# Expert down products with a split 64-row tile first, full slot transposes, and silu on the gate alone

### What is the reference?

```python
h = tok(x)                                  # patch embedding, 4 images x 256 tokens x 192
h = h + attn(layernorm(h))                  # 12 heads of 64
y = layernorm(h).reshape(1024, 192)
probs = softmax(y @ Wr); topk_p, topk_i = top_k(probs, 2); topk_p /= topk_p.sum(-1)
order = argsort(-score, axis=1)[:, :320]    # each of 8 experts takes at most 320 tokens
dispatch = y[order]                         # 8 x 320 x 192
gate = silu(einsum('ech,ehi->eci', dispatch, w1))     # 768 inner columns
up = einsum('ech,ehi->eci', dispatch, w3)
expert_out = einsum('eci,eih->ech', gate * up, w2) * weight
routed = zeros.at[order].add(expert_out)
out = h + routed + silu(y @ s1) * (y @ s3) @ s2
```

### What was edited?

The 64-row tile of each expert is padded with zero rows, so that every transpose has 128 rows. The tiles of the down product are taken in the order 64-row tile, first, second; the 64-row tile is computed as two halves of 96 output columns, one on PSUM partitions 0 to 63 and one on 64 to 127 of the same bank, of which ScalarE copies the first and VectorE the second. The gate and the up product have semaphores of their own: silu waits for the gate's, the multiply for silu and the up's. VectorE's sixth piece of the next weights' low part moves behind the low part of the slots and the copy of the half tile.

```diff
+            nc.gpsimd.memset(xd[CT[2]:P, :, 2, :], 0.0).then_inc(xd_padded, 1)
...
+        YE_ORDER = (2, 0, 1)
...
-                for s, rows in enumerate(CT):
-                    pool.wait_ge(ye_copied, 3 * e + s + 1)
+                for i, s in enumerate(YE_ORDER):
+                    rows = CT[s]
+                    pool.wait_ge(ye_copied, 3 * e + i + 1)
+                    if rows < P:
+                        pool.wait_ge(ye_half_copied, e + 1)
...
-                    t = product(bank[:, pair + half, 0:w], weights[:, :, at:at + P], x_hi[:, :, cols], x_lo[:, :, cols])
-                t.then_inc(gu_done, 1)
+                    product(bank[:, pair + half, 0:w], weights[:, :, at:at + P], x_hi[:, :, cols],
+                            x_lo[:, :, cols]).then_inc(up_done if half else gate_done, 1)
...
-                    for s, rows in enumerate(CT):
-                        t = nc.tensor.transpose(bank[:, c, s * P:s * P + rows], xd[0:rows, par, s, c * P:(c + 1) * P],
-                                                ident[0:rows, 0:rows])
+                    for s in range(len(CT)):
+                        t = nc.tensor.transpose(bank[:, c, s * P:(s + 1) * P], xd[:, par, s, c * P:(c + 1) * P], ident[:])
...
-                for s, rows in enumerate(CT):
-
-                    if not (isinstance(e, int) and 3 * e + s < 2):
-                        pe.wait_ge(ye_copied, 3 * e + s - 1)
+                for i, s in enumerate(YE_ORDER):
+                    rows = CT[s]
+
+                    if not (isinstance(e, int) and 3 * e + i < 2):
+                        pe.wait_ge(ye_copied, 3 * e + i - 1)
+                    if i == 2:
+                        pe.wait_ge(ye_half_copied, e + 1)
+                    bk = 2 + (3 * par + i) % 2
                     for m in range(FM):
-                        t = mm(bank[0:rows, 2 + (3 * par + s) % 2, 0:D], he[:, m, s * P:s * P + rows], w2e[:, par, m],
-                               start=(m == 0), stop=(m == FM - 1))
+                        if rows == P:
+                            t = mm(bank[:, bk, 0:D], he[:, m, s * P:(s + 1) * P], w2e[:, par, m],
+                                   start=(m == 0), stop=(m == FM - 1))
+                        else:
+                            for half in range(2):
+                                t = mm(bank[half * rows:(half + 1) * rows, bk, 0:D // 2], he[:, m, s * P:s * P + rows],
+                                       w2e[:, par, m, half * (D // 2):(half + 1) * (D // 2)],
+                                       start=(m == 0), stop=(m == FM - 1))
                     t.then_inc(ye_done, 1)
...
-                sc.wait_ge(gu_done, n + 1)
+                sc.wait_ge(gate_done, n + 1)
...
                 vec.wait_ge(gate_ready, n + 1)
+                vec.wait_ge(up_done, n + 1)
...
+            def other_half(e, par, stored):
+
+                if stored is not None:
+                    vec.wait_ge(added[par], stored)
+                vec.wait_ge(ye_done, 3 * e + 1)
+                ts(ye[0:CT[2], par, 2, D // 2:D], bank[CT[2]:2 * CT[2], 2 + (3 * par) % 2, 0:D // 2], wn[0:CT[2], par, 2, 0:1], None,
+                   ALU.mult).then_inc(ye_half_copied, 1)
...
                 for m in range(FM):
                     mul_hidden(len(MSTEPS) + FM * e + m, m, he[:, m], CAP)
-                    if splits:
+                    if splits and m < FM - 1:
                         next_lo(e, par, m)
                 if not (isinstance(e, int) and e == EXPERTS - 1):
                     rest_slots(e + 1, 1 - par, added_before)
+                other_half(e, par, stored)
+                if splits:
+                    next_lo(e, par, FM - 1)
```

More of the change, by code:

```diff
@@ L260, in vit_tower @@
         late_zeroed = sem("late_zeroed")
+        xd_padded = sem("xd_padded")
         sct_done = sem("sct_done")
@@ L269, in vit_tower @@
         slot_ready = sem("slot_ready")
-        gu_done = sem("gu_done")
+        gate_done = sem("gate_done")
+        up_done = sem("up_done")
         gate_ready = sem("gate_ready")
@@ L277, in vit_tower @@
         ye_copied = sem("ye_copied")
+        ye_half_copied = sem("ye_half_copied")
         ys_done = sem("ys_done")
@@ L483, in next_hi @@
                 pool.wait_ge(raw_in[1 - par], 16 * landed)
-                pool.wait_ge(gu_done, len(MSTEPS) + FM * e + FM)
+                pool.wait_ge(up_done, len(MSTEPS) + FM * e + FM)
                 pool.sem_inc(reg_waited, 1)
@@ L853, in shared_part @@
                 at = half * FF + m * P
-                t = product(bank[:, up_bank(n) if half else gate_bank(n), :], ws[:, :, at:at + P], x2_hi[:, :, cols], x2_lo[:, :, cols])
-                if half:
-                    t.then_inc(gu_done, 1)
+                product(bank[:, up_bank(n) if half else gate_bank(n), :], ws[:, :, at:at + P], x2_hi[:, :, cols],
+                        x2_lo[:, :, cols]).then_inc(up_done if half else gate_done, 1)
             def shared_hidden(n):
@@ L984, in expert @@
                 pe.wait_ge(hid_ready, len(MSTEPS) + FM * e + FM)
-                for s, rows in enumerate(CT):
-                    if not (isinstance(e, int) and 3 * e + s < 2):
-                        pe.wait_ge(ye_copied, 3 * e + s - 1)
-                    for m in range(FM):
-                        t = mm(bank[0:rows, 2 + (3 * par + s) % 2, 0:D], he[:, m, s * P:s * P + rows], w2e[:, par, m],
-                               start=(m == 0), stop=(m == FM - 1))
+                for i, s in enumerate(YE_ORDER):
[5 more added lines that the diff above has]
+                    bk = 2 + (3 * par + i) % 2
+                    for m in range(FM):
+                        if rows == P:
[6 more added lines that the diff above has]
+                                       start=(m == 0), stop=(m == FM - 1))
                     t.then_inc(ye_done, 1)
+            pe.wait_ge(xd_padded, 1)
             turn_slots(0, 0, first=True)
@@ L1212, in copy_out @@
                     sc.wait_ge(added[par], stored)
-                for s, rows in enumerate(CT):
-                    sc.wait_ge(ye_done, 3 * e + s + 1)
-                    fn(ye[0:rows, par, s], bank[0:rows, 2 + (3 * par + s) % 2, 0:D], ACT.Copy,
+                for i, s in enumerate(YE_ORDER):
+                    rows = CT[s]
+                    sc.wait_ge(ye_done, 3 * e + i + 1)
+                    cols = D if rows == P else D // 2
+                    fn(ye[0:rows, par, s, 0:cols], bank[0:rows, 2 + (3 * par + i) % 2, 0:cols], ACT.Copy,
                        scale=wn[0:rows, par, s, 0:1]).then_inc(ye_copied, 1)
@@ L1627, in next_lo, with expert @@
                         x.then_inc(raw_split, 1)
-            def expert(e, par, added_before=None, splits=True):
+            def other_half(e, par, stored):
[4 more added lines that the diff above has]
+                   ALU.mult).then_inc(ye_half_copied, 1)
+            def expert(e, par, added_before=None, splits=True, stored=None):
                 if not (isinstance(e, int) and e == 0):
@@ L1644, in _ @@
             with vec.Fori(1, EXPERTS // 2 - 1) as ee:
[L1645 to L1648, removed]
+                expert(2 * ee, 0, 48 * ee, stored=48 * ee)
+                expert(2 * ee + 1, 1, 48 * (ee + 1), stored=48 * ee)
+            expert(EXPERTS - 2, 0, 48 * (EXPERTS // 2 - 1), stored=48 * (EXPERTS // 2 - 1))
+            expert(EXPERTS - 1, 1, splits=False, stored=48 * (EXPERTS // 2 - 1))
 def _interp(n_in, n_out):
```

### What did one profiled run look like?

One profiled execution on the slowest core, in us unless ns is written; L12 is line 12 of the kernel. 1 busy time (PEld: TensorE's weight loads), 2 busy tenths in 40 slices (PEclk: granted clock), 3 DMA queues, 4 the chain that ended last, 5 costly groups with the idle time before them and its releaser, 6 DMA issues.

```text
span 410.6 us, 7120 instructions
## 1 busy us (share of the span) xinstructions
PE 374.0 (91%) x2471; PEld 311.9 (76%) x2471; DVE 237.7 (58%) x683; ACT 173.8 (42%) x463; POOL 144.7 (35%) x129
## 2 busy tenths in 40 slices
PE   0996896999999999999799999999999999999985
PEld 0654665867877787787587777989989999899884
DVE  2600556888497578658947799524366474484420
ACT  1162135577578757848735431012223232232221
POOL 7777101234355234000003035502453533634214
PEclk9996699699999999999999999999999999999999
DMA  8970000000446200000000011258425627433012
GB/s 191 346 288 5 2 1 2 1 2 10 121 163 234 86 0 0 0 2 1 2 0 2 1 46 70 91 158 323 114 93 176 217 75 243 160 107 84 10 16 24
DMA packets 14826, 35.55 MB, mean 87 GB/s; under 512 B 3728, under 2 KB 10368, under 8 KB 13520
## 3 DMA queue, kind: packets, MB, share of 16 engines
q1 hardware_dynamic: 8656, 24.73, 18.0%
q0 software_dynamic: 6144, 10.48, 10.2%
HBM read 27.48 MB, written 7.75 MB: 86 GB/s over the span
## 4 chain that ended last, share of the span: by engine, by line
PE 71%; DVE 10%; POOL 8%; issue 5%; ACT 4%; DMA 1%; ACTq 0%; POOLq 0%; DVEq 0%
PE bank L990 11%; PE bank L511 8%; POOL g L381 7%; PE bank L515 5%; PE bank L512 5%; PE bank L514 5%; PE bank L513 5%; PE bank L711 5%; PE bank L683 4%; PE bank L695 4%; PE bank L907 4%; PE bank L796 4%; DVE wins L1596 2%; ACT prob L1101 1%; POOL out_tokens L476 1%
## 5 line engine op out<-in xcount | busy, mean ns | idle before, releaser
L1182 ACT ACTIVATE gate<-bank 128x320 f32<-128x320 f32 (+1 forms) x60 | 28.2, 470 | 81.6 <-PE bank L515 81.4
L1499 DVE TENSOR_TENSOR he<-gate,bank 128x320 f32<-128x320 f32 x48 | 23.4, 488 | 59.9 <-ACT gate L1182 59.9
L990 PE MATMUL bank<-w2e,he 128*128 128x192 f32 (+1 forms) x288 | 50.0, 330 | 2.0 <-issue 1.1
L476 POOL DMA_INDIRECT out_tokens<-ye,wn x24 | 36.6, 1525 | 38.6 <-ACT ye L1215 30.2
L990 PEld LDWEIGHTS bank<-w2e,he 128*128 128x128 f32 (+1 forms) x288 | 43.5, 172 | 6.9 <-issue 4.8
L1101 ACT ACTIVATE prob<-bank,negmax 128x256 f32<-128x256 f32 x96 | 44.5, 472 | 6.8 <-DVE negmax L1368 6.8
L1368 DVE TENSOR_REDUCE negmax<-bank 128x2 f32<-128x512 f32 x48 | 32.9, 685 | 11.5 <-PE bank L683 11.3
L486 POOL TENSOR_SCALAR we<-raw 128x3072 fp32r<-128x3072 f32 x6 | 16.5, 2751 | 52.5 <-PE bank L515 45.9
L381 POOL DMA_INDIRECT g<-in_x,idx_s x32 | 31.2, 976 | 10.4 <-issue 9.5
L695 PE MATMUL bank<-ident,prob 128*128 128x128 f32 x192 | 30.3, 281 | 3.1 <-ACT prob_t L1110 3.0
L1376 DVE TENSOR_SCALAR prob<-prob,rinv 128x256 f32<-128x256 f32 x96 | 30.7, 362 | 1.7
(11 more groups left out here) (232 smaller groups left out, 881.5 us busy)
## 6 DMA issues: line engine op xcount, KB each, us to landing
raw<-in_w SPq DMA_DIRECT2D x8, 1536.0 KB, 7.0
w2e<-in_w SPq DMA_DIRECT2D x6, 576.0 KB, 5.8
slots_in<-empty POOLq DMA_DIRECT2D x4, 645.0 KB, 3.4
xd<-slots_in SPq DMA_DIRECT2D x8, 258.0 KB, 4.9
raw<-in_w POOLq DMA_DIRECT2D x4, 384.0 KB, 3.5
w2e<-in_wqkv SPq DMA_DIRECT2D x1, 1152.0 KB, 7.5
wq_rest<-in_wqkv SPq DMA_DIRECT2D x1, 1152.0 KB, 10.0
w2e<-in_w POOLq DMA_DIRECT2D x2, 576.0 KB, 5.6
```

The costliest lines, as they stand in the source:

```text
L476: nc.gpsimd.indirect_dma_start(out=out, out_offset=bass.IndirectOffsetOnAxis(ap=wn[0:rows, par, s, 1:2].bitcast(I32), axis=0), in_=ye[0:ro ...
L990: t = mm(bank[0:rows, 2 + (3 * par + s) % 2, 0:D], he[:, m, s * P:s * P + rows], w2e[:, par, m], start=(m == 0), stop=(m == FM - 1))
```

### How long did it take before?

| what | value |
|---|---|
| median of 3 runs | 409.62 us (409.5 to 411.85) |
| the profiled execution's own time | 412.71 us |
| its span | 410.6 us |
| TensorE busy | 374.0 us (91%) |
| VectorE busy | 237.7 us (58%) |
| ScalarE busy | 173.8 us (42%) |
| GpSimd busy | 144.7 us (35%) |
| share of TensorE in the chain that ended last | 71% |
| expert stage, silu (ScalarE, 48 times) | 438 ns each |
| expert stage, multiply of gate and up (VectorE, 48 times) | 488 ns each |

### What did the forecast say?

TensorE was taken to bound the expert stage, almost without idle time. Savings of 7 x 1.0 + 1.0 = 8 us, less about 0.7 for the bank wait, gave 7.3 us: 402.3 us, range 399.5 to 406.5.

### Faster or slower?

New time over old: 0.9755, so faster.

The kernel after took 399.98 us (median of 4, 399.71 to 400.77) beside 410.29 us for the kernel before, a ratio of 0.9755 (95% interval 0.9732 to 0.9778). The forecast was 402.3 us, range 399.5 to 406.5. Some executions of a kernel fall into a slower state; medians and ratios are of the others, which leaves out one execution each of the kernels with the halves in turn (409.95 us) and with the sixth piece in its old place (409.57 us).

The account below looks back on a forecast made before the run.

Parts of the forecast that it names:

- The 64-row tile: Down product, each expert: 24 short passes in disjoint column groups put at 1.3 us instead of 2.0, 0.7 us saved.
- the attention's value product: Evidence for overlap: eight 256-column passes, sides alternating, take 1.08 us, little more than half their time in turn.
- The slower rival: 64-row tile: each of 24 loads needs 0.1 us, tile 2.6 us, full bank wait, about 412 us; no separate chance.
- halves that run in turn: 64-row tile: the halves do not overlap, kernel time 406 to 407 us; no separate chance.
- Full transposes and silu on the gate alone: Before the down product: two 64-row reloads dropped, about 0.3 us; hidden rows ready when transposes end, silu being 0.44 us.
- The bank wait: Third down tile, every expert: waits for VectorE's copy of the second half, 0 to 0.2 us lost, about 0.7 altogether.
- The chain: Expert's end: GpSimd's 2.75 us rounding holds up VectorE's small copies, 1.21 us instead of 0.17, delaying the second half's copy.
- The time of the copy: VectorE's copy of the second half was to end some 4.2 us after the up product.
- the time at which TensorE would want the bank: Third down tile: wants its bank about when the half's copy ends, some 4.2 us after the up product.
- the sum: Whole kernel: 7 x 1.0 + 1.0 = 8 us saved, less about 0.7 for the bank wait: 7.3 us.
- Expert 7: Last expert, no transposes: 1.0 us gain; silu's 0.44 goes from the down product's 1.09 us idle time.
- its last scatter: End of the last expert: the scatter, now of 128 rows, costs 0.15 us more.

### Why was the prediction right on the whole, and which of its terms were off?

**The main cause.** The kernel became about 10 us faster (410.29 to 399.98 us), 9.06 us of it in the expert stage, because TensorE's stretch between the last up product of an expert and the first product of the next got shorter. From the start of the transposes to the next expert's first product it was 7.47 us in the kernel before (316.66 us to the line below, expert 2), 6.29 us after in expert 1, whose third down tile waits for its PSUM bank, and 5.87 us in expert 6, which has no such wait.

```profile
324.13 0.42 PE L511 MATMUL bank<-xd_hi,we 128*128 128x320 f32 x1
```

The largest single part is the overlap of the two halves of the 64-row tile in disjoint column groups: with the halves computed in turn, and nothing else changed, the 192 short passes covered 15.2 us of TensorE instead of 9.7, and the expert stage was 3.16 us longer. In expert 6, 1.52 us shorter than before, each part undone alone cost its own price: the overlap 0.68 us, silu behind the up product 0.39, transposes of 64 rows 0.21, the half tile last 0.17, together 1.45 (a rough sum, as silu and the transposes act on the same start of the down product). The gain also depends on VectorE's order: with its sixth weight piece back ahead of the slots' low part the stage was 3.67 us longer, as the copy of the second half then came too late. The losses of the whole stage cannot be added up to the gain, because they act through the same wait.

**The 64-row tile, forecast at 1.3 us and 0.7 us saved.** The forecast was that two halves in disjoint column groups overlap. The mechanism was right, the size somewhat low: the tile took 1.15 us from its first product to the next tile's, where it had taken about 2.1 us (322.04 to 324.13 us in the kernel before), a little more than the 12 passes of 0.17 us that the forecast counted; 0.9 us saved and not 0.7. Reading it off the attention's value product, whose alternating sides overlap, was sound. The slower rival, in which every weight load needs 0.1 us, did not come: 24 loads fitted in 1.05 us. The other, halves that run in turn, was priced at 406 to 407 us, too high: with them in turn the kernel took 404.90 us. The Trainium skill, "TensorE: Matmul & The Clock Gate", Part 3 on packing small matmuls, says that small matmuls placed in different tiles of the array run at the same time, and that a tile's column follows from the partition at which its output starts; the 9.7 and 15.2 us of the same passes agree.

**Full transposes and silu on the gate alone, forecast at about 0.3 us an expert together.** Without a wait behind them they were worth 0.4 us: the down product starts 0.85 us after the transposes start instead of 1.26 to 1.31. The down product needs both, the transposes off TensorE and the hidden rows (gate times up) ready, so neither part gives the whole alone: with silu behind the up product again the start came at 1.25 us, with 64-row transposes at 1.08. In expert 6, undoing silu's part cost 0.39 us and undoing the transposes' part 0.21 us.

**The bank wait, forecast at 0 to 0.2 us an expert: the term that was mis-sized most.** The third down tile takes the bank of the half tile again and waits until VectorE has copied the second half out. That cost about 0.4 us in each of experts 0 to 5 (15.24 us beside the 14.81 of expert 6, whose GpSimd rounds nothing). The forecast had it in every expert; experts 6 and 7 are free of it. The chain had been named rightly: rounding on GpSimd, 128x4 copy on VectorE held up (1.54 us instead of 0.17), slots' low part, copy of the half, third tile. With the half's copy moved ahead of the slots' low part the six experts took 14.82 to 14.84 us and the stage 2.47 us less. The time of the copy was right too: forecast some 4.2 us after the up product, it ended 4.26 us after the start of the transposes, which follow the up product at once, in expert 1 (296.37 to 300.63 us). What failed was the time at which TensorE would want the bank, forecast as about the same: by the pace of expert 6 the second tile's passes were out after about 3.9 us (an estimate: 298.37 us plus 1.94, half of the 3.88 us of expert 6's two full tiles). Of the difference 0.15 us come from the half tile, faster than forecast. And the third tile's first pass came only 0.14 us after the copy had ended. The copy is tied to GpSimd's rounding, not to TensorE.

**Why the sum still held.** About 0.9 us net were forecast for each of seven experts, and 1.09 to 1.16 came in the six with the wait and 1.52 in the one without. Expert 7 gave 0.73 us and not 1.0: its last scatter, now of 128 rows, took 1.57 us instead of 1.43, and the program ended 2.32 us after it instead of 1.92. Two errors in the seven, a gain put too low (1.0 instead of 1.52) and a loss put too low (0.1 instead of 0.4), have opposite signs, and that they partly cancel is luck. The gain as a whole was forecast too low all the same, 7.3 us where 10.3 came, so that the 399.98 us lie only 0.5 us above the lower end of the range. About 1.2 us of the gain lie outside the expert stage; the shared expert's stretch was 0.23 us shorter, and what is left is smaller than what the earlier stages differ by between executions of the same code, so no cause is claimed for it.

**Small parts that the wait swallowed.** With silu behind the up product again, experts 0 to 5 lost nothing, and with 64-row transposes they lost nothing either: TensorE only waited in another place. The first place of the half tile saves about 0.2 us, and brings the bank wait of about 0.4 us into experts 0 to 5; with the tile last the stage was 0.58 us shorter, and the median of 399.63 us is not told apart from the 399.98.

### What carries over to other kernels?

Where a tile fills half the columns of the array, try splitting it over both column groups with the halves alternating: here it went from about 2.1 to 1.15 us, and one after the other the same passes took 1.82. After such a gain look for what now arrives last: here a copy of 64x96 numbers stood on VectorE behind a copy of 128x4 that GpSimd held up, and as long as that wait stands, other savings ahead of it show little gain or none. Undo the parts one at a time and read an iteration in which the wait is absent, to see what each part is worth without it.

### What did the runs show of the hardware?

- A VectorE copy of 128x4 floats between two SBUF tiles took 0.17 us alone and 1.54 us beside GpSimd's 2.75 us rounding, and the subtraction of 64x512 from two SBUF inputs 0.69 and 2.85 us, while a VectorE multiply of gate and up and the copy of the half, which each read one tensor from PSUM, kept their 0.49 and 0.32 us beside it. The Trainium skill, "SBUF — State Buffer", section "Who interferes with whom", states this lock: a VectorE copy in a two-port mode contends with GpSimd, and so does an instruction with two SBUF inputs when GpSimd reads SBUF; one with at most one SBUF input, outside the two-port modes, does not. The four times agree, though the trace does not show in which mode the copy ran.
- The overlap of two column groups was not twofold: 15.2 us became 9.7, a factor of 1.57, for passes of 96 columns.
- The granted clock before 100 us differed between executions of the same code: in the profile with a mean of 0.90 the shared expert began at 215.2 us, in the six with 0.93 to 0.95 between 209.3 and 211.0. Differences of 1% are here better read from the stage than from the whole time.
